# Adding the residual by an accumulating transfer into DRAM instead of on VectorE

## The edit

x no longer goes to on-chip memory at the end of a tile. Instead it is copied from the input to the output inside DRAM by SyncE's queue, one tile ahead; VectorE only multiplies, and GpSimd issues a transfer that adds `g_sb` to what stands in the output. The buffer `xr` is gone. `o_out` is now counted by GpSimd's transfer.

```diff
-        xr = sb("xr", [128, C])
+        o_x = sem("o_x")
...
+            for t in range(NT):
+                po.wait_ge(o_x, 16 * (t + 1))
+                po.wait_ge(fin_ve, t + 1)
+                po.dma_start(out=out_d[sl(t), :], in_=g_sb[:],
+                             accum_op=ALU.add).then_inc(o_out, 16)
+            po.wait_ge(o_out, 16 * NT)
...
             def load_xs(t):
-                sp.dma_start(out=xr[:], in_=x_d[sl(t), :]).then_inc(d_xs, 16)
+                sp.dma_start(out=out_d[sl(t), :], in_=x_d[sl(t), :]).then_inc(o_x, 16)
                 sp.dma_start(out=s_ld[:], in_=s_s[sl(t), :]).then_inc(d_xs, 16)
...
-            def store_out(t):
-                sp.wait_ge(fin_ve, t + 1)
-                sp.dma_start(out=out_d[sl(t), :], in_=g_sb[:]).then_inc(o_out, 16)
...
                 if t > 0:
-                    store_out(t - 1)
+                    sp.wait_ge(fin_ve, t)
                     load_xs(t)
                 transpose_h(2 * t + 1)
-            store_out(NT - 1)
+            sp.wait_ge(o_x, 16 * NT)
             sp.wait_ge(o_out, 16 * NT)
...
             def final(t):
                 ve.wait_ge(gate_ac, t + 1)
-                ve.wait_ge(d_xs, 32 * (t + 1))
-                ve.tensor_tensor(g_sb[:], g_sb[:], s_ld[:], ALU.mult).then_inc(dstep, 1)
-                nd += 1
-                ve.wait_ge(dstep, nd)
-                ve.tensor_tensor(g_sb[:], g_sb[:], xr[:], ALU.add).then_inc(fin_ve, 1)
+                ve.wait_ge(d_xs, 16 * (t + 1))
+                ve.tensor_tensor(g_sb[:], g_sb[:], s_ld[:], ALU.mult).then_inc(fin_ve, 1)
```

More of the change, by code:

```diff
@@ L1249, in final @@
             def final(t):
-                nonlocal nd
                 ve.wait_ge(gate_ac, t + 1)
-                ve.wait_ge(d_xs, 32 * (t + 1))
-                ve.tensor_tensor(g_sb[:], g_sb[:], s_ld[:], ALU.mult).then_inc(dstep, 1)
-                nd += 1
-                ve.wait_ge(dstep, nd)
-                ve.tensor_tensor(g_sb[:], g_sb[:], xr[:], ALU.add).then_inc(fin_ve, 1)
+                ve.wait_ge(d_xs, 16 * (t + 1))
+                ve.tensor_tensor(g_sb[:], g_sb[:], s_ld[:], ALU.mult).then_inc(fin_ve, 1)
             for t in range(NT):
```

## The computation

```python
xn = layernorm(x)
s  = layernorm(attn(layernorm(xn)) @ w_out.T)
h  = silu(fp4(xn) @ fp4(w_gate).T) * (fp4(xn) @ fp4(w_up).T)   # 1024 -> 2816
g  = silu(fp4(h) @ fp4(w_down).T)                              # 2816 -> 1024
out = x + s * g
```

## Baseline

| | us |
|---|---|
| time, median of 3 runs | 2473.65 (2471.23 to 2475.07) |
| the profiled execution, span of the slowest core | 2470.6 |
| spans of the 8 cores | 2447.5 to 2470.6 |
| TensorE busy | 2254.0 (91%) |
| VectorE busy | 2124.6 (86%) |
| ScalarE busy | 1522.3 (62%) |
| GpSimd busy | 4.2 (0%) |

### Profiler output for the unedited kernel

How to read it: one execution, slowest core, us unless ns; L and a number is a source line. 1 busy time by engine, 2 the same in 40 slices (tenths; PEclk the granted TensorE clock), 3 DMA queues, 4 the chain that set the end, 5 groups by cost and what they waited for, 6 DMA issues and landing times.

```text
span 2470.6 us, 40426 instructions; the slowest of 8 cores (2447.5 to 2470.6 us)
## 1 busy us (share of the span) xinstructions
PE 2254.0 (91%) x12264; PEld 922.1 (37%) x12264; DVE 2124.6 (86%) x2532; ACT 1522.3 (62%) x1842; POOL 4.2 (0%) x20
## 2 busy tenths in 40 slices
PE   3789999999999999989998968999999999999996
PEld 2333333333333333322322223444444444444443
DVE  6688999889889999989999238999999999999986
ACT  0446788899889999988998933333333333333332
POOL 0000000000000000000000000000000000000000
PEclk9889999999999999999999988999999999999998
DMA  7432223232232223243222315343333333333322
GB/s 174 126 75 72 73 72 91 74 88 68 78 91 78 73 76 84 76 134 118 79 77 74 99 39 154 87 98 80 98 90 86 90 84 92 84 83 92 83 75 75
DMA packets 215598, 218.69 MB, mean 89 GB/s; under 512 B 157792, under 2 KB 161888, under 8 KB 214240
## 3 DMA queue, kind: packets, MB, share of 16 engines
q1 hardware_dynamic: 214944, 216.06, 32.7%
q10 hardware_dynamic: 448, 0.03, 0.0%
HBM read 141.59 MB, written 45.88 MB: 76 GB/s over the span
## 4 chain that ended last, share of the span: by engine, by line
DVE 38%; PE 33%; issue 17%; DMA 7%; ACT 4%; DVEq 1%; SPq 1%; POOL 0%; ACTq 0%; POOLq 0%
PE ps_o L1532 7%; PE ps_o L1476 6%; PE ps_o L1534 5%; DVE hm L1189 4%; DVE hg L1214 4%; PE ps_a L1515 4%; DVE hu L1202 4%; DVE hg L1200 4%; PE ps_b L1515 3%; DMA rb<-rr_s 3%; ACT expb L1333 2%; DMA rr_s<-rr 2%; PE ps_o L1580 2%; DVE hm L1194 2%; DVE qt L1121 1%
## 5 line engine op out<-in xcount | busy, mean ns | idle before, releaser
L1333 ACT ACTIVATE expb<-ps_a,nbias 128x1024 bf16<-128x1024 f32 x576 | 617.4, 1072 | 97.5 <-PE ps_a L1515 37.0
L1333 ACT ACTIVATE expb<-ps_b,nbias 128x1024 bf16<-128x1024 f32 (+1 forms) x576 | 589.7, 1024 | 61.4 <-PE ps_b L1515 25.3
L1532 PE MATMUL ps_o<-expb,VhX 128*128 128x512 bf16 (+3 forms) x1152 | 430.9, 375 | 24.1 <-DVE U L1053 21.8
L1534 PE MATMUL ps_o<-expb,VhX 128*128 128x512 bf16 (+3 forms) x1152 | 421.2, 368 | 0.0
L1563 PE MATMUL ps_b<-wg_sb,xqF 128*128 128x512 bf16 (+1 forms) x768 | 283.6, 370 | 45.3 <-ACT hu L1374 45.3
L1580 PE MATMUL ps_o<-wd_sb,hqT 128*128 128x512 bf16 x1408 | 310.4, 380 | 13.3 <-DMA hqT<-hq 13.3
L1563 PE MATMUL ps_a<-wg_sb,xqF 128*128 128x512 bf16 (+1 forms) x768 | 278.7, 363 | 7.4 <-ACT hu L1374 7.3
L1566 PE MATMUL ps_b<-wu_sb,xqF 128*128 128x512 bf16 (+1 forms) x768 | 283.6, 370 | 0.0
L1566 PE MATMUL ps_a<-wu_sb,xqF 128*128 128x512 bf16 (+1 forms) x768 | 278.7, 363 | 0.0
L1515 PE MATMUL ps_a<-QT,KT 64*128 64x512 bf16 (+1 forms) x1152 | 220.7, 378 | 15.1 <-ACT expb L1333 9.6
L1515 PE MATMUL ps_b<-QT,KT 64*128 64x512 bf16 (+2 forms) x1152 | 213.6, 366 | 10.7 <-ACT expb L1333 6.0
(11 more groups left out here) (128 smaller groups left out, 3131.4 us busy)
## 6 DMA issues: line engine op xcount, KB each, us to landing
x_t<-L_attn_x SPq DMA_DIRECT2D x32, 512.0 KB, 4.9
rb<-rr_s SPq DMA_DIRECT2D x128, 128.0 KB, 4.0
xr<-L_attn_x SPq DMA_DIRECT2D x32, 512.0 KB, 4.4
out<-g_sb SPq DMA_DIRECT2D x32, 512.0 KB, 3.1
qv<-L_ffn_w_gate SPq DMA_DIRECT2D x22, 512.0 KB, 4.2
qv<-L_ffn_w_up SPq DMA_DIRECT2D x22, 512.0 KB, 4.7
qv<-L_ffn_w_down SPq DMA_DIRECT2D x16, 704.0 KB, 5.1
xv<-L_attn_x SPq DMA_DIRECT2D x20, 512.0 KB, 4.5
```

Of the source, the lines that this page charges most:

```text
L1333: ac.activation(expb[:, e % NB, :, j0:512], simp[:, :, j0:512], AF.Exp, bias=nbias[:, s % 2, w:w + 1]).then_inc(ex_ac, 1)
L1532: pe.matmul(ao0[:, j0:512], VhX[:, k, 0:128], expb[:, e % NB, 0, j0:512], start=(k == 0), stop=(k == kvmax - 1), skip_group_check=True)
L1534: pe.matmul(ao1[:, j0:512], VhX[:, k, 64:192], expb[:, e % NB, 1, j0:512], start=(k == 0), stop=(k == kvmax - 1), skip_group_check=True).t ...
```

## Expected

VectorE was taken to pace the second stage before the change, and TensorE after it. From 2474 us, 28 gained there and 2 lost at the end gave 2448 us, range 2437 to 2477.

## Measured

About level: a run takes 0.41% less time than it did.

| | before | after |
|---|---|---|
| time, median, us | 2474.36 (4 runs) | 2463.9 (4 runs), 2461.73 without the disturbed one |
| ratio of undisturbed runs | | 0.9959, 95% interval 0.9942 to 0.9975 |
| first gate to last gate (the write of `g_sb`), median of 8 cores, us | 928.3 (926.6 to 931.7) | 911.7 (911.3 to 920.8) |
| start of the last gate to the end, median of 8 cores, us | 6.8 | 11.4 |

What follows compares the result with a forecast made beforehand.

Steps and rivals of the forecast that it cites:

- the mechanism's start: Second stage, the feed-forward half: VectorE paces the tiles at 29.7 us each; the change takes 42 us of work from it.
- VectorE's own need: Second stage, per tile: VectorE's time without its real wait, falling from about 29.0 to 27.7 us with the addition gone.
- TensorE's 28.2: Second stage, per tile: TensorE's floor of 28.2 us for 140 matmuls, at 149 in 30 us without a gap.
- slack to subtract: Second stage: VectorE's wait for ScalarE's magnitudes, 19.8 us in about 30 tiles, 0.7 us taken off 29.7 a tile.
- a coupling of the two engines: Second stage: two buffers couple VectorE and TensorE and x-quantizing tiles are heavier, so about 28.8 us a tile, not 28.2.
- 28 were forecast: Second stage: 0.9 us gained in each of 31 tiles, 28 us in all.
- not 2: End of the kernel: the last addition saves 1.3 us, a slower transfer costs perhaps 3, so 2 us come back.
- The forecast's 3 us for the slower transfer: Last tile: the accumulating transfer, exposed only there, costs perhaps 3 us more than the plain store, which landed in 3.1.
- The feared way to the other side: Second stage: transfer over 25 us holds `g_sb`, delaying ScalarE and TensorE 3 us a tile; about 2540 us; chance of slower 0.15.

## Afterwards

### Why the prediction was wrong

**The direction and the mechanism's start were right.** The forecast was 2448 us, 26 less; measured were 2463.9, 10 less. The addition is gone from VectorE, GpSimd carries the transfer, and the pace of the second stage before was indeed VectorE's.

**The step that failed: "VectorE's own need falls ... to 27.7 us a tile, below TensorE's 28.2, so the stage turns TensorE-bound".** It took the whole addition, 1.3 us a tile, as saved, and counted VectorE's wait for ScalarE's magnitudes as slack to subtract. Both are wrong for one reason, which is the main cause of the small gain: the addition stood in the shadow of a hand-over. VectorE gives the scaled h to ScalarE, which needs 1.38 us for the magnitudes, and VectorE has the multiplication and the addition (2.47 us) to do meanwhile. From the start of the multiplication VectorE now goes on after 1.66 us instead of 2.47, of which 0.44 is a new wait; its waits for the magnitude grew from 19.8 to 42.0 us. So 0.81 of the 1.33 us is saved and 0.52 is lost in a tile.

Three changed kernels show it. With the hand-over taken away in the second half of every tile (VectorE's rounding read a constant buffer), the stage, counted from ScalarE's first write of `g_sb` (the gate) to its last, went from 911.7 to 902.0 us; the same edit in the kernel with the addition brought at most 2 us. And with the multiplication left out too, 35 us of VectorE's busy time, the stage was only 2.4 us shorter, while the wait grew to 74.2 us.

**The average over tiles hid the cycle.** The prediction divided 921.8 us by 31 to get 29.7, which mixes in more light tiles (those that don't quantize x) at the end; the steady cycle was 90.6 us for three tiles, 30.2 each. Two tiles of three also quantize x, and there VectorE's chain with its hand-over sets the pace after the change too, 31.28 us; for the light third tile it would need 25.67 (measured with 4 matmuls less for TensorE). That is 29.4 us a tile, above TensorE's 28.2, where the prediction had 27.7: 0.5 of the difference is the average, 0.7 the wait that was subtracted, and 0.5 the uncovered hand-over. So outside the last three tiles the stage did not turn TensorE-bound.

**TensorE had two smaller shares.** In the second half of a light tile ScalarE makes its magnitude late, since it first empties a bank that TensorE has just finished; VectorE waits mostly 1.01 us there instead of 0.44, and with 4 matmuls (0.86 us) less per tile mostly 0.44. And TensorE paces the last three tiles: they took 79.5 us before and 79.4 after on one core, with 149 matmuls in 30 us, and 76.0 with the 4 matmuls less, so nothing of the addition's time came back there. The shorter down projection took 6.1 us off the whole stage, about half of them in these last tiles. The prediction had named a coupling of the two engines and put 0.6 us a tile on it, as a distance from a TensorE floor.

**The sum, with measured terms.** The addition was 31 x 1.33 = 41 us of VectorE's work from the first gate to the last. Off go 4 us in the last three tiles, which TensorE paces; 28 x 0.52 = 15 for the uncovered hand-over in the others; and about 5 for the late magnitude in nine light tiles, mostly 0.57 in each. That leaves 17, and the stage was 16.6 us shorter (28 were forecast); of the 25 us that didn't come back the hand-over has 15. Less 4.6 at the end: 12, where the time shows 10, within its interval of 6 to 14.

**The end cost 4.6 us, not 2.** The transfer lands 8.2 us after its issue, against 3.1 for the plain store, and is issued half a us later after VectorE's end; minus the addition's 1.3. With a plain store in its place and no residual the kernel needed 5.4 us from the last gate to the end instead of 11.4, and the stage was as long (911.1 against 911.7 us). The forecast's 3 us for the slower transfer was an estimate with no row under it.

**The feared way to the other side didn't come near.** It asked for a transfer of over 25 us; it took 8.2, or 10.7 at the most on any core of the changed kernel, and `g_sb` was free some 15 us before the next gate (issue at 2194.76, next gate at 2217.83 us).

### What to carry to other kernels

Before counting a removed instruction as saved time, look at what runs on the other engines during it: if the next instruction of the same engine waits for a hand-over that began before it, only what exceeds the hand-over is saved. The test is in the timeline: the latency of the round trip (here 1.38 us and the signals on both sides, 1.57 us of waiting with nothing to cover it) against what is left to cover it. Where tiles differ in weight and buffers are two deep, sum the cycle engine by engine over its heavy and light tiles instead of comparing averages, look at the last tiles by themselves, and price a changed last transfer on its own, since the end has nothing to hide it.

### What the runs showed of the hardware

An accumulating transfer of 512 KB from on-chip memory into DRAM, issued by GpSimd, lands after 5.6 to 9.7 us, median 8.2, against 2.7 to 3.5 for the same bytes stored by SyncE's queue (each on the slowest core). No run here separates the adding from the way of issue. The Trainium skill, "DMA: Bandwidth & Descriptors", section "Anatomy of one DMA — SWDGE (gpsimd) path", fits a transfer of GpSimd's as 2.0 us plus bytes / 436e3, which gives 3.2 us as an estimate for 524,288 bytes; the accumulating one measured here is two and a half times that, and the measurement decides.

VectorE's instructions hardly got longer beside GpSimd's issue (the first instruction of its rounding, which runs beside it in every second half, took 1623 ns on average after and 1620 before), and the issue kept to 844 to 991 ns. "SBUF — State Buffer" in the Trainium skill, section "SBUF: two separate sides", says that GpSimd is shut out from writing descriptors while VectorE runs in a two-port mode. No such stall is seen in this kernel's 32 issues; no run here puts the issue beside an instruction in that mode on purpose.
